# Moving VectorE's feature map of the chunk three ahead behind the addition of the numerator

## What was changed

The call of `features` for the chunk three ahead moves within `attend`, from in front of the three products to behind the addition of the numerator, ahead of `between(5)` and of den. Nothing else changes: the same instructions run, with the same waits, and POOL, PE, ACT and SP keep their code.

```diff
@@ attend(g, m, between)
                 n, s = GROUP * g + m, m % GROUP
                 q = qk[:, s, 0:D].rearrange("p (h d) -> p h d", d=HD)
-                if exists(g, m + 3):
-                    features(g, m + 3)
                 for b, (h0, h1) in enumerate(HEADS):
                     ve.wait_ge(pre_done, 3 * n + b + 1)
...
                 ve.wait_ge(summed, n + 1)
                 after(ve, o_done, n)
                 ve.tensor_tensor(inter_ps, inter_ps, num[:, :], ALU.add).then_inc(inter_used, 1)
+                if exists(g, m + 3):
+                    features(g, m + 3)
                 between(5)
                 ve.wait_ge(inter_used, n + 1)
                 ve.tensor_scalar(den[:, :], heads(inter_ps)[:, :, HD], DEN_MIN, None, ALU.max).then_inc(den_done, 1)
```

## What the kernel has to compute

```python
q, k, v = x @ Wq.T, x @ Wk.T, x @ Wv.T          # 16 heads of 8
q, k = elu(q) + 1.0, elu(k) + 1.0               # the feature map
kv_cumsum = cumsum(einsum('blhd,blhe->blhde', k, v), axis=1)
k_cumsum  = cumsum(k, axis=1)
out = einsum('blhd,blhde->blhe', q, kv_cumsum)
out = out / clip(einsum('blhd,blhd->blh', q, k_cumsum), 1e-06, None)
x = layernorm(x + out @ Wo.T)
# experts: rms norm, router logits, softmax, the best two, their weights
# act = gelu(x @ gate0) * (x @ gate1); sum over two experts of weight * (act @ linear)
x = layernorm(x + experts(x))
```

## Where the time went without the edit

| | us |
|---|---|
| median of 3 runs | 236.42 |
| lowest and highest | 236.21, 236.98 |
| profiled execution | 237.81 |
| its span | 235.9 |
| DVE busy | 152.2 (64%) |
| PE busy | 160.1 (68%) |
| POOL busy | 123.3 (52%) |
| ACT busy | 92.1 (39%) |

### One profiled run, no edit

How to read it: one execution, slowest core, us unless ns; L and a number is a source line. 1 busy time by engine, 2 the same in 40 slices (tenths; PEclk the granted TensorE clock), 3 DMA queues, 4 the chain that set the end, 5 groups by cost and what they waited for, 6 DMA issues and landing times.

```text
span 235.9 us, 3616 instructions
## 1 busy us (share of the span) xinstructions
PE 160.1 (68%) x780; PEld 115.4 (49%) x781; DVE 152.2 (64%) x485; ACT 92.1 (39%) x312; POOL 123.3 (52%) x110
## 2 busy tenths in 40 slices
PE   2887998495495872988414000999999999972560
PEld 0454654363363551665314000687888888851440
DVE  0569999768877688689544890365666666630761
ACT  3234465161153522045422100465656566630270
POOL 5683550913336676327157771055666666661760
PEclk9999999989589796599555555699999999998575
DMA  5749200000000001001001362212323233214732
GB/s 157 210 93 394 94 15 22 0 11 11 0 24 3 23 11 37 12 11 47 25 11 45 92 173 53 67 48 80 89 79 92 81 90 85 78 47 139 264 89 67
DMA packets 18624, 17.52 MB, mean 74 GB/s; under 512 B 2881, under 2 KB 16193, under 8 KB 18481
## 3 DMA queue, kind: packets, MB, share of 16 engines
q1 hardware_dynamic: 16304, 12.66, 18.7%
q0 software_dynamic: 2304, 4.69, 6.2%
HBM read 10.61 MB, written 6.73 MB: 74 GB/s over the span
## 4 chain that ended last, share of the span: by engine, by line
PE 29%; DVE 20%; issue 17%; POOL 14%; DMA 8%; ACT 7%; SPq 1%; POOLq 1%; DVEq 0%; ACTq 0%
DVE prod L942 7%; POOL zbuf L458 6%; POOL both L489 6%; PE bank L535 6%; PE bank L522 3%; PE bank L702 3%; DVE num L949 3%; ACT junk L773 2%; PE bank L691 2%; DMA zin<-zbuf 2%; DMA pl<-both 2%; PE bank L693 2%; PE bank L692 2%; DMA both<-yout,zin 2%; PE bank L730 2%
## 5 line engine op out<-in xcount | busy, mean ns | idle before, releaser
L489 POOL DMA_INDIRECT both<-yout,zin x39 | 37.4, 960 | 33.0 <-issue 17.8
L444 POOL TENSOR_TENSOR kv<-v,qk 128x1152 f32<-128x1152 f32 x16 | 34.9, 2178 | 25.0 <-DVE qk L916 24.9
L535 PE MATMUL bank<-kv,C 128*128 128x432 f32 (+1 forms) x96 | 39.6, 555 | 6.2 <-DVE prod L942 6.2
L458 POOL DMA_INDIRECT zbuf<-rows,slot x32 | 32.4, 1012 | 17.0 <-issue 8.6
L535 PEld LDWEIGHTS bank<-kv,C 128*128 128x128 f32 x96 | 19.7, 221 | 23.0 <-issue 15.0
L942 DVE TENSOR_TENSOR prod<-bank,qk 128x432 f32<-128x432 f32 (+1 forms) x48 | 24.5, 548 | 2.2 <-PE bank L535 2.2
L702 PE MATMUL bank<-w_l,actT 128*128 x156 | 24.6, 280 | 1.1 <-ACT actT L878 1.1
L702 PEld LDWEIGHTS bank<-w_l,actT 128*128 128x128 f32 x156 | 20.4, 190 | 8.6 <-issue 8.6
L682 PE MATMUL bank<-C,zin 128*128 128x128 f32 x39 | 11.3, 290 | 17.8 <-DMA zin<-zbuf 17.8
L1195 DVE COPY yout<-bank 128x128 f32<-128x128 f32 x39 | 11.4, 292 | 18.3 <-PE bank L702 18.3
L916 DVE SCALAR_TENSOR_TENSOR qk<-eqk,rqk 128x256 f32<-128x256 f32 x16 | 12.8, 799 | 14.8 <-ACT v L743 14.8
(11 more groups left out here) (140 smaller groups left out, 317.3 us busy)
## 6 DMA issues: line engine op xcount, KB each, us to landing
zin<-zbuf SPq DMA_DIRECT2D x39, 65.0 KB, 1.9
w_g<-in_gate_w SPq DMA_DIRECT2D x4, 512.0 KB, 6.1
pl<-both SPq DMA_DIRECT2D x8, 256.0 KB, 4.9
xTs<-in_xT SPq DMA_DIRECT2D x16, 64.0 KB, 2.1
w_l<-in_lin_w SPq DMA_DIRECT2D x1, 1024.0 KB, 9.3
out<-pl SPq DMA_DIRECT2D x8, 128.0 KB, 1.8
both<-yout,zin POOLq DMA_INDIRECT x39, 2.2
zbuf<-pads SPq DMA_DIRECT2D x8, 65.0 KB, 2.3
```

Source lines behind the costliest of these rows:

```text
L444: pool.tensor_tensor(kv[:, s, :].rearrange("p (h e d) -> p h e d", e=HE, d=HD), a, b, ALU.mult).then_inc(kv_done, 1)
L458: pool.indirect_dma_start(zbuf, bass.IndirectOffsetOnAxis(ap=slot[:, g, r, j:j + 1].bitcast(U32), axis=0), rows[:, GROUP * g + j, r, :], N ...
L489: pool.indirect_dma_start(both, bass.IndirectOffsetOnAxis(ap=zin[:, b, D + 1:D + 2].bitcast(U32), axis=0), yout[:, b, :], None).then_inc(p ...
L535: pe.matmul(pre_ps[b][:, 0:c1 - c0], const("tri"), kv[:, s, c0:c1], start=True, stop=True)\
```

## Measured

Faster: a run takes 4.4% less time than it did.

The changed kernel takes 226.41 us (median of four runs, 224.44 to 227.28), the kernel before, timed beside it, 236.59 (236.21 to 236.98): ratio 0.9558, with a 95% interval of 0.9492 to 0.9624. The forecast was 226.0. Two later sets of runs of the same two kernels gave 0.9493 (0.9436 to 0.955) and 0.9559 (0.9503 to 0.9616). A ratio leaves out the executions that took over 1.5% more than the fastest of their kernel, a median keeps them, so the two can differ by over 1 us.

A forecast was written before the change was run, and what follows sets the result against it. DVE bounds the plain steps; in routed steps waits do, chiefly features behind ACT's v (14.8 us). Gains of 2.8 (start), 3.75 (second group) and 3.85 (third) sum to 10.4 us: 236.42 becomes 226.0, range 222.5 to 230.5.

The forecast's parts named there:

- Plain steps: Steps before routing: features between addition and den cover den's wait, 0.11 us less, 4.26 us in place of 4.37.
- The first attended chunk: Start: products no longer stand behind features waiting for v; chunk 5's products 2.8 us earlier, bounds 1.1 and 3.0.
- the replay: The forecast's timeline, recomputed with the profiled rows' durations in the new order: 10.4 us less, 226.0 us; chance 0.50.
- Routes 0 and 1: Second group: waits for v and held features go, shift still held by the outer product; third product 5.0 us ahead.
- Route 2: Second group: the outer product now holds ind in the routing chain, giving back 2.2 us; dlog 4.55 us ahead.
- Route 3: Second group: esum not held, weights just in front of the outer product; base 6.55 us ahead; 0 to 2.1 us held.
- Third group: Same four steps again: 3.85 us more, base 10.4 us ahead at 83.95, and the last root equally earlier.
- rival B: Third group: less PE idle time brings the clock back for the prefix, 1.95 us; 224.2, down to 223.5; chance 0.17.
- rivals beyond 230.5: Outcomes above the range's upper end: another chain, held den or rden, or an unseen wait (0.04); some 0.13 left out.
- D: Slower: outer products hold den, rden and o, rden some 2.1 us in nine feature maps' steps; 245 us; chance 0.05.
- C: In the groups another chain, independent of the features' place, takes over; only 2.8 to 4 won, 232 to 233.6; chance 0.06.
- A: More is held or late: weights lose the race in route 3, some loss at the start; 227 to 229; chance 0.18.

The follow-up runs named there:

- the seventh experiment: Changed kernel plus 14 idle 128x128 matmuls on PE in each route 3, which change no result: 224.72 us, ratio 0.9453 to the kernel before.
- the third experiment: Changed kernel, but features stand behind the addition only from chunk 5 on, in front for chunks 0 to 4: 229.32 us, ratio 0.9607 to the kernel before.
- The fourth experiment: Changed kernel, with POOL also waiting for the shift before the outer product behind each root (two places): 224.90 us, ratio 0.9458 to the kernel before.
- the fifth: Changed kernel, with POOL also waiting in route 2 for the next chunk's second product before its outer product: 223.69 us, ratio 0.9406 to the kernel before.
- sixth experiments: Changed kernel, but in route 2 of the groups features stand between the third product and the numerator: 224.77 us, ratio 0.9408 to the kernel before.
- the first experiment: The changed kernel timed again with no edit: 227.34 us (224.28 to 230.35), ratio 0.9493 to the kernel before.
- the second experiment: Changed kernel, but features stand behind the addition only for chunks 0 to 4, in front from chunk 5 on: 236.84 us, ratio 0.9974 to the kernel before.

## Afterwards

### Why the prediction was right, and where it was not

The sum was 10.4 us, and 10.2 were measured. The terms follow as the distance between before and after at the same instruction. The last column is the seventh experiment, which is the changed kernel but for its idle matmuls from 51.82 us on, in a profile whose first prefix took 2.84 us, like that of the kernel before (2.89):

| up to | before | predicted | after | won, predicted | won | first prefix 2.84 |
|---|---|---|---|---|---|---|
| products of chunk 5 | 37.04 | 34.24 | 35.88 | 2.8 | 1.2 | 34.31 |
| third product, chunk 6 | 47.69 | 42.72 | 44.75 | 5.0 | 2.9 | 43.18 |
| dlog, first group routed | 58.41 | 53.86 | 55.88 | 4.55 | 2.5 | 54.31 |
| base | 63.36 | 56.8 | 58.83 | 6.55 | 4.5 | |
| base, third group | 94.38 | 83.95 | 86.42 | 10.4 | 8.0 | |
| last root | 120.22 | 109.8 | 110.54 | 10.4 | 9.7 | |

The first two rows of that column:

```profile
34.31 1.11 DVE L944 TENSOR_TENSOR prod<-bank,qk 128x432 f32<-128x432 f32 x2
...
43.18 0.45 DVE L944 TENSOR_TENSOR prod<-bank,qk 128x288 f32<-128x288 f32 x1
```

*Plain steps.* Right: 4.24 us for 4.26.

*The first attended chunk.* Right, in mechanism and in size. Between the two profiles the win is only 1.2 us of 2.8, but 1.5 us of that distance is the slower first prefix, 4.05 us for 2.89, which costs the old order as much (the table of the third experiment). At equal first prefixes the win is 2.7 us, and the seventh experiment's products of chunk 5 start at 34.31, 0.07 us from the replay. The measured 1.2 lies just above the prediction's lower bound of 1.1, but that bound stood for something else, PE keeping its old pace; the prediction had no case for a first prefix that varies between executions.

*Routes 0 and 1.* Right but for the mean, held 0.5 us by the outer product of the step before; I had checked the shift against POOL and not the mean. The slow first prefix (1.5 us) and the mean (0.5) are the whole 2.0 us that are missing at dlog; where the first prefix is short, third product and dlog stand 0.46 and 0.45 us behind the replay, which is the mean alone. From o to the third product the win is 2.5 us, as forecast, shift held included. The fourth experiment shows that hold to be real time: 1.6 us per group when taken away.

*Route 2.* Right: ind held to the end of the outer product, dlog giving back 0.4 as forecast; the fifth and sixth experiments take the hold away or shorten it, by the amount expected (2.0 and 1.35 us from shift to dlog).

*Route 3.* Right: +2.0 us at base, esum free, the weights 0.08 us in front of POOL. The rule of the Trainium skill, "SBUF — State Buffer", § Who interferes with whom, that the first to start holds, agrees for VectorE: the weights at 61.36, 0.08 us in front of the outer product, took 0.16 us, and ind at 52.14, 0.05 us behind its start, took 2.17. That GpSimd is blocked in its turn no row shows; the outer product of 61.44 took its usual 2.18 us.

*Third group.* 3.4 us in place of 3.85 up to its base; the 0.4 is lost ahead of dlog, and the cause is open. Behind it more than half of rival B came true: the prefix took 2.81 us in place of 4.05, and the third root is 9.2 us earlier (95.08 for 104.29). From this base to the last root the win grows by 1.7 us, which the replay had at nothing. That and 0.8 us in the experts' part, which the first experiment shows to vary by more than that between executions, cover what the slow first prefix and the mean had lost. That the total came within 0.2 us of the sum is luck; what the replay had right is its order of events and most of its terms. The 0.7 us that the prediction took for the least difference to be told was also too small: the executions of the changed kernel lie 2.8 to 6 us apart. And its rivals beyond 230.5 have chances of 0.15 together, for which it wrote some 0.13.

*Rivals.* D is out: rden took 242 to 253 ns in all sixteen places, and the nine of which D spoke now start 0.03 to 0.04 us inside an outer product. That is a thin margin, but the row at 80.13 lay 1.3 us inside one:

```profile
L964 DVE RECIPROCAL rden<-den x16: 242/253/253, 18.0 to 104.4; 128x16 f32<-128x16 f32 x16
```

C is out by the time itself and by the third experiment; A's races were won. B was right in kind: more than half of it came in the third group, and the seventh experiment prices what is left at some 2 us.

What stays open is why the part behind the last root takes 114.9 us in one execution and 118.3 in another; a later rise of the clock is a part of it, and nothing here was aimed at it. Nor is it shown why the first prefix takes 2.73 us in one execution and 4.05 in the next.

### What to carry to other kernels

When an instruction that releases GpSimd is moved, write down where GpSimd's next instruction will then lie and check every VectorE instruction of two SBUF inputs, or tensor_scalar, within it: each such overlap costs the rest of GpSimd's instruction, and the overlap can be moved by one wait on GpSimd. An instruction whose result isn't needed for three steps should not stand ahead of those needed at once, behind a wait of its own. Where an engine is put off to avoid an overlap, look first at what is queued behind it. Before two profiles are compared at the same instruction, see that the work ahead of it ran at the same pace in both; here that alone made 1.5 us.

### What the hardware showed beyond that

Beside an outer product of 2.18 us these were held to its end: scalar_tensor_tensor of 128x256, tensor_tensor of 128x4 and 128x32, and tensor_scalar of 128x4, all within SBUF, some of them with 4 columns of work. Each had started behind it, and ended within 0.1 us of its end (the feature map within 0.3). Not held: tensor_reduce of 1152 columns, anything with an operand in PSUM, and reciprocal. POOL's outer product was not slower for it, 2.16 to 2.19 us throughout. Beside POOL's scatters the tensor_tensor of 128x32 kept its 0.19 us, while a tensor_scalar of 128x4 took up to 0.36 in place of 0.16 (the mean at 99.20 in the second experiment). The other way round, beside VectorE's tensor_tensor of 128x512 the scatters at 127.66 and 129.30 in the profile after took 1.33 and 1.50 us in place of 0.96.
